# One fused transformer kernel, four places: the loading of the first weights, the clearing of the experts' rows, the order of an attention loop, and a product moved from ScalarE to VectorE

## The chip, the cores and the metric

The kernel runs on one core of one Trainium2 chip. Its time is the device time of one execution in microseconds; three executions gave 2548.23, 2547.07 and 2554.68 us, the median is 2548.23 us. TensorE multiplies matrices, VectorE (DVE), ScalarE (ACT) and GpSimd (POOL) work elementwise, SyncE (SP) only issues DMAs here. Each engine runs its own list of instructions in order and waits on semaphores for the others.

## The reference, cut to what matters

A token table is looked up for 64 x 64 = 4096 tokens of 256 features, and four blocks are added to it one after the other:

```python
h = tok(x)
h = h + attn0(layernorm(h))      # 16 heads, relative positions
h = h + ffn0(layernorm(h))       # 8 routed experts, 2 of them per token, and 2 shared ones
h = h + attn1(layernorm(h))      # 2 heads of 128, half of each rotated, causal
h = h + ffn1(layernorm(h))       # attention with 8 query and 2 key/value heads, then 8 experts, 2 per token
```

The last block quantises its weights, its keys and its values to 4 bits in groups of 128 and turns them back:

```python
def qgroup(w):
    w2 = w.reshape(-1, GS)
    wmax = jnp.max(w2, -1, keepdims=True)
    wmin = jnp.min(w2, -1, keepdims=True)
    scales = jnp.clip(wmax - wmin, 1e-05, None) / QMAX
    base = jnp.clip(jnp.round(-wmin / scales), 0.0, QMAX)
    wq = (jnp.clip(jnp.round(w2 / scales) + base, 0.0, QMAX) - base) * scales
    return wq.reshape(shp)
```

## The kernel before

The rows h stay in SBUF as 32 tiles of 128 tokens (TILES = 32, P = 128, U = 4 tiles to a chunk). The program is a row of phases with a barrier of all engines between them: `attn0`, `ffn0_attn1`, `block1` (first `block1_weights`, then the last attention), `route`, `experts`, `combine`. The change touches `ffn0_attn1` and `block1`.

**`ffn0_attn1`, weights.** SyncE loads three pieces of the last block's expert weights (L1477, through `ew.load`, L905), the router (L1479), and then for each of w1, w3 and w2 the eight routed and the two shared experts (L1481 to L1487). They are staged in memory that later pieces of the expert weights use, which is why SyncE waits at L1489 for the casts before it loads more. ScalarE waits for all six (L1617), casts all ten experts to a high f16 part (L1618, L1619), VectorE makes the low parts (L1783, L1785), and TensorE begins only then (L1918).

**Chunks.** A loop over 8 chunks of 4 tiles makes the shared experts (only R..E of the weights are read there), chooses the experts, and scatters the rows by expert. Then 39 tiles of 256 rows go through the routed experts (MTILES = 39).

**Expert weights of the last block** (class `ExpertWeights`, L840) are prepared beside all this: step j loads a piece, finds its extremes on VectorE (L945), rounds on ScalarE (L980), clips on GpSimd (L988, 9 of 14 groups) and VectorE (L995), scales on VectorE (L1004), and transposes on TensorE (L1015). Each step is cut in 6 parts, and one part stands at the end of each round of the loops.

**The attention loop** (L1585, L1693, L1829, L1967, one list for each engine) is a software pipeline written by hand. In round i each engine works for several tiles: `t = i - 2` means that this part is done for tile i - 2. i runs from -9 to 39. The parts of one tile, in their order:

- GpSimd gathers two rows of each token from the experts' results (L1598, t = i + 9), VectorE adds them to h and takes the layer norm's statistics (L1859, L1740, t = i + 6); every fourth round GpSimd makes the inverse deviations of a chunk (L1554, L1556), VectorE an offset (L1752); ScalarE makes the normalised rows (L1727, t = i + 1)
- TensorE transposes them ("ax", L1973, t = i), ScalarE and VectorE split them in a high and a low part (L1697, L1839)
- products for queries and keys ("aq") and values ("av", t = i - 1), copied by ScalarE (L1709, L1712); GpSimd's three products for the rotation (L1605 to L1609, t = i - 1), VectorE's sum of them (L1835, t = i - 2)
- transposes ("at", L1981, t = i - 2), ScalarE's copy (L1701), scores ("as", L1988, t = i - 3), VectorE's mask and maximum (L1844, L1848), ScalarE's exponentials (L1718, t = i - 3), VectorE's reciprocal of the sum (L1852, t = i - 4), GpSimd's product with it (L1589, t = i - 4)
- transposes of the probabilities ("ap", t = i - 5), product with the values ("ao", L2014, t = i - 6), its two parts (L1723, L1866), the output product ("ay", t = i - 7) and its sum into h (L1871)

Within a round, GpSimd's list is: product L1589, deviations, gathers, rotation, clips. PSUM has six banks in a ring for these parts; the ring's order is the list at L1400.

**Clearing.** The rows that the last block's experts will read must be zero where no token is put. At the end of the phase SyncE issues 39 DMAs of a zero tile (L1539), behind the last stores of expert weights, and waits for them.

**`block1`, the last attention**, is a pipeline too, over tiles t, with f = t + 2, n = t + 1, b = t - 1. For tile f ScalarE copies keys and values from PSUM (L2353), VectorE finds their extremes (L2416, L2417), the scale and its inverse (L2422 to L2426) and the limits (L2428 to L2435), ScalarE multiplies keys and values with the inverse scale, one instruction for each of the four heads, since its scale is one number for each partition:

```python
for i in range(2 * KVH):
    last = nc.scalar.activation(kv[:, f.k % 2, i, :], kv[:, f.k % 2, i, :], ACT.Copy,
                                scale=inv[:, f.k % 2, i:i + 1])
```

VectorE rounds and clips in two wide steps (`digits`, L2444, L2446) that wait for this. GpSimd takes the power of tile b (L2313), which waits for VectorE's L2491, then makes the sine and cosine parts of the queries (L2294, L2298), the products with the scale (L2323) and the same parts of the keys; VectorE's sum L2474 waits for them. In VectorE's list L2491 stands between the limits and `digits`.

## Time and profile before

| what | us |
|---|---|
| median of three runs | 2548.23 |
| the profiled execution | 2553.08 |
| its span (first to last instruction) | 2551.3 |
| `ffn0_attn1`, from its first DMA to the next phase's | 802.2 (417.13 to 1219.37) |
| in it, the first tile of the attention loop transposed and copied | 923.9 |
| the last attention's loop, about | 529 |

Busy over the span: TensorE 69%, VectorE 59%, GpSimd 54%, ScalarE 49%. These are means over stages with different limits, so the page's shares don't tell what a stage waits for. In the rows below, a timeline row is: start, duration, engine, line, operation, what is written and read, shape, and in brackets the idle time before it and what ended that. A row with x2 or x4 has several instructions in one. A group's row is: line, engine, operation, names, shapes, count, busy time in us, mean ns of one, idle time of the engine before them and what ended it. SPq is SyncE issuing a DMA. All times are from the start of the span.

### The profile page before, as it was taken

How to read it: one execution, taken by the hardware profiler on the slowest of the kernel's cores; microseconds unless marked ns; L12 is line 12 of the kernel's file. 1: busy time of each engine (PE TensorE's matmuls, PEld its weight loads, DVE VectorE, ACT ScalarE, POOL GpSimd, SP SyncE). 2: the span in 40 equal slices, each digit the busy share in tenths (PEclk: the TensorE clock that was granted, in tenths of full speed). 3: DMA queues.
4: the chain of work that ended last, by engine and by line, in shares of the span. 5: the costliest groups of instructions: out<-in, count | busy, mean ns of one | idle time of the engine just before them, and what ended most of it. 6: DMA issues, size and time to landing. Idle time of an engine off the chain costs nothing. (4 is left out here: it accounts for less than half of the span.)

```text
span 2551.3 us, 51047 instructions
## 1 busy us (share of the span) xinstructions
PE 1751.8 (69%) x16952; PEld 1336.8 (52%) x16953; DVE 1496.4 (59%) x3138; ACT 1261.0 (49%) x3129; POOL 1377.9 (54%) x1546
## 2 busy tenths in 40 slices
PE   3889983555547736675168888888207999999950
PEld 1567663333336624454036666666106888888840
DVE  3678761888976575563668888887302333333333
ACT  2577651466646735554236666666003444444420
POOL 5566452286744487751147887787372333333346
PEclk9899997767768868898579999999558999999975
DMA  3765643313445621104200000000227211111135
GB/s 118 189 171 155 172 105 110 103 62 113 164 160 192 198 90 34 66 17 164 75 7 1 1 1 1 1 1 1 103 99 286 77 41 37 37 41 41 33 127 154
DMA packets 150402, 226.43 MB, mean 89 GB/s; under 512 B 78288, under 2 KB 105168, under 8 KB 143696
## 3 DMA queue, kind: packets, MB, share of 16 engines
q1 hardware_dynamic: 125168, 165.87, 20.2%
q0 software_dynamic: 13824, 37.77, 4.6%
q10 hardware_dynamic: 11232, 20.45, 2.5%
q8 instruction: 107, 1.75, 0.3%
q14 instruction: 71, 0.58, 0.1%
HBM read 114.15 MB, written 109.90 MB: 88 GB/s over the span
## 5 line engine op out<-in xcount | busy, mean ns | idle before, releaser
L2804 POOL TENSOR_TENSOR ex_ul<-ex_u,ex_uh 128x256 f16<-128x256 f32 x273 | 183.3, 671 | 365.7 <-ACT ex_uh L2843 365.7
L2893 DVE SCALAR_TENSOR_TENSOR ex_u<-ex_silu,ex_scales,bank 128x256 f32<-128x256 f32 x273 | 131.1, 480 | 233.2 <-ACT ex_silu L2838 172.9
L988 POOL TENSOR_SCALAR ew_stage<-ew_stage,ew_lowest,ew_highest 128x128 f32<-128x128 f32 x216 | 189.5, 886 | 41.2 <-ACT ew_stage L980 30.6
L2843 ACT CAST ex_uh<-ex_u 128x256 f16<-128x256 f32 x273 | 110.7, 405 | 204.4 <-DVE ex_u L2893 192.9
L219 PE MATMUL bank<-ex_weights,ex_uh 128*128 x546 | 149.0, 273 | 23.7 <-POOL ex_ul L2804 23.6
L2838 ACT ACTIVATE ex_silu<-bank,ex_scales 128x256 f32<-128x256 f32 x273 | 129.3, 474 | 67.9 <-PE bank L221 65.7
L2957 PE MATMUL bank<-ex_xh,ex_weights 128*128 128x256 f16 x546 | 149.8, 274 | 8.4 <-SPq L2794 6.0
L2294 POOL TENSOR_TENSOR b_sin_part<-b_qkv,b_cos_sin 128x128 f32<-128x128 f32 (+1 forms) x128 | 135.2, 1076 | 28.7 <-ACT b_qkv L2353 26.2
L2958 PE MATMUL bank<-ex_xl,ex_weights 128*128 128x256 f16 x546 | 149.4, 274 | 0.0
L221 PE MATMUL bank<-ex_xh,ex_weights 128*128 128x256 f16 x546 | 149.4, 274 | 0.0
L220 PE MATMUL bank<-ex_xl,ex_weights 128*128 128x256 f16 x546 | 149.4, 274 | 0.0
L219 PE MATMUL bank<-ex_xh,ex_weights 128*128 128x256 f16 x546 | 149.4, 274 | 0.0
L220 PE MATMUL bank<-ex_weights,ex_uh 128*128 x546 | 149.0, 273 | 0.0
L221 PE MATMUL bank<-ex_weights,ex_ul 128*128 x546 | 148.8, 273 | 0.0
L1015 PE MATMUL bank<-ident,ew_stage 128*128 128x128 f32 x336 | 66.8, 338 | 114.3 <-DVE ew_stage L1004 84.6
L980 ACT ACTIVATE ew_stage<-ew_stage,ew_round,ew_inv_scale 128x128 f32<-128x128 f32 x336 | 138.1, 485 | 5.9 <-DVE ew_inv_scale L961 5.9
L436 POOL TENSOR_TENSOR a_s<-a_s,a_max 128x1024 f32<-128x1024 f32 x32 | 67.5, 2111 | 124.0 <-DVE a_max L568 124.0
L2343 ACT ACTIVATE b_s<-bank,b_minus_max 128x128 f32<-128x128 f32 x256 | 92.3, 393 | 77.8 <-DVE b_minus_max L2451 77.8
L480 ACT COPY a_qr<-bank 128x512 f32<-128x512 f32 x128 | 77.1, 703 | 91.0 <-PE bank L667 91.0
L1015 PEld LDWEIGHTS bank<-ident,ew_stage 128*128 128x128 f32 x336 | 48.8, 173 | 126.5 <-issue 88.2
L2298 POOL TENSOR_TENSOR b_qkv<-b_qkv,b_cos_sin 128x1024 f32<-128x1024 f32 x64 | 101.2, 1582 | 5.0
L2877 DVE TENSOR_TENSOR ex_xl<-bank,ex_xh 128x512 f16<-128x512 f32 x39 | 27.0, 692 | 127.0 <-ACT ex_xh L2829 127.0
(440 smaller groups left out, 6322.7 us busy)
## 6 DMA issues: line engine op xcount, KB each, us to landing
qr<-a_qr SPq DMA_DIRECT2D x32, 1024.0 KB, 4.8
ew_stage<-in_L_ffn_w SPq DMA_DIRECT2D x24, 896.0 KB, 6.1
wx<-ew_turned SPq DMA_DIRECT2D x8, 2240.0 KB, 10.4
ex_weights<-wx SPq DMA_DIRECT2D x8, 2240.0 KB, 8.6
a_srel<-qr SPq DMA_DIRECT2D x64, 256.0 KB, 4.8
f_xn<-routed_rows SPq DMA_DIRECT2D x39, 256.0 KB, 3.0
expert_rows_out<-f_silu_and_u SPq DMA_DIRECT2D x39, 256.0 KB, 2.3
expert_rows_in<-f_zero_rows SPq DMA_DIRECT2D x39, 256.0 KB, 3.1
```

The source lines that it names most:

```text
L219: nc.tensor.matmul(out, a[0], b[0], start=start, stop=False)
L220: nc.tensor.matmul(out, a[0], b[1], start=False, stop=False)
L221: return nc.tensor.matmul(out, a[1], b[0], start=False, stop=stop)
L980: self.core.nc.scalar.activation(x, x, ACT.Identity, bias=self.magic[:, :], scale=self.col(self.inv, j)[:, g:g + 1])\
L988: self.core.nc.gpsimd.tensor_scalar(x, x, self.col(self.lo, j)[:, g:g + 1], self.col(self.hi, j)[:, g:g + 1], ALU.max, ALU.min).then_inc(s ...
L1015: last = self.core.nc.tensor.transpose(bk.tile(job)[:, n * P:(n + 1) * P], self.st[:, j % self.SLOTS, g, :], self.core.ident[:, :])
L2294: nc.gpsimd.tensor_tensor(sin[:, :, f, :], src[:, :, 1 - f, :], rot[:, 1, f * 64:(f + 1) * 64].unsqueeze(1).to_broadcast([P, n, 64]), ALU. ...
L2804: nc.gpsimd.tensor_tensor(ul[:, j % SL, :], uu[:, j % SL, :], uh[:, j % SL, :], ALU.subtract)\
L2838: nc.scalar.activation(sil[:, j % SL, :], bk.tile(("p", j))[:, 0:MT], ACT.Silu, scale=sc[:, j // FB, j % FB:j % FB + 1])\
L2893: nc.vector.scalar_tensor_tensor(uu[:, j % SL, :], sil[:, j % SL, :], sc[:, j // FB, FB + j % FB:FB + j % FB + 1], bk.tile(("p", j))[:, MT ...
L2957: nc.tensor.matmul(sums, wq, xh[:, i, kd, :], start=True, stop=False)
L2958: nc.tensor.matmul(sums, wq, xl[:, i, kd, :], start=False, stop=False)
```

## The change

It has four parts. (1) The shared experts' weights are loaded first and alone, and cast and split first; the routed ones are loaded behind them, with semaphores of their own, and cast and split in chunk 0, between the chunk's own work and the second half of its part of the expert weights (on VectorE behind the statistics). The first three pieces of the last block's weights come last. (2) The 39 clearing DMAs are issued in the attention loop, each time a tile's first transposes are done. (3) The attention loop has one round more: the rotated sum, the transposes, the scores, the exponentials and all that follows are one round later, the parts stand in another order in each engine's list, queries and keys have three buffers instead of two, values seven instead of six. (4) In the last attention the four ScalarE instructions become one product on VectorE.

```diff
-                for j in range(3):
-                    ew.load(sp, j, bk, a)
                 sp.dma_start(str_[:, :, :], a["L0_ffn_router_w"].rearrange("(k p) n -> p k n", p=P)).then_inc(router, 16)
...
                 for i, n in enumerate(("w1", "w3")):
-                    sp.dma_start(st13[:, i, 0:R, :, :], a["L0_ffn_routed_" + n].rearrange("e (k p) n -> p e k n", p=P))\
-                        .then_inc(loaded, 16)
                     sp.dma_start(st13[:, i, R:E, :, :], a["L0_ffn_shared_" + n].rearrange("e (k p) n -> p e k n", p=P))\
                         .then_inc(loaded, 16)
...
                 pl.load(sp, a)
-                sp.wait_ge(w_done, 2)
+                for i, n in enumerate(("w1", "w3")):
+                    sp.dma_start(st13[:, i, 0:R, :, :], a["L0_ffn_routed_" + n].rearrange("e (k p) n -> p e k n", p=P))\
+                        .then_inc(routed_loaded, 16)
+                sp.dma_start(st2[:, 0:R, :], a["L0_ffn_routed_w2"].rearrange("e p n -> p e n")).then_inc(routed_loaded, 16)
+                for j in range(3):
+                    ew.load(sp, j, bk, a)
+                sp.wait_ge(routed_w_done, 2)
...
-                for j in range(first_later, ew.STEPS + 2):
-                    weights(j)
+                clears = 0
+                for i in range(a_first, a_last):
+                    if later_step(i)[1] == 0:
+                        weights(later_step(i)[0])
+                    if live(i):
+                        full(sp, "ax", i)
+                        for t in range(clears, (i + 1) * MTILES // TILES):
+                            sp.dma_start(a["rows_in"][t * MT:(t + 1) * MT, :].rearrange("(p b) d -> p (b d)", b=2), zero[:, :])\
+                                .then_inc(cleared, 16)
+                        clears = (i + 1) * MTILES // TILES
...
ScalarE, in chunk 0:
+                        if k == 0:
+                            act.wait_ge(routed_loaded, 3 * 16)
+                            nc.scalar.activation(flat(w13h[:, :, routed, :, :]), flat(st13[:, :, routed, :, :]), ACT.Copy, scale=WS)\
+                                .then_inc(routed_wh_done, 1)
+                            nc.scalar.activation(flat3(w2h[:, routed, :]), flat3(st2[:, routed, :]), ACT.Copy, scale=WS)\
+                                .then_inc(routed_wh_done, 1)
The ring of banks (TensorE runs a round in this order):
-            order += [(n, t) for n, t in (("ax", i), ("at", i - 2), ("as", i - 3), ("ap", i - 5), ("aq", i - 1), ("av", i - 1),
-                                          ("ao", i - 6), ("ay", i - 7)) if live(t)]
+            order += [(n, t) for n, t in (("ax", i), ("as", i - 4), ("ao", i - 7), ("ap", i - 6), ("at", i - 3), ("aq", i - 1),
+                                          ("av", i - 1), ("ay", i - 8)) if live(t)]
The last attention, ScalarE:
-                        after(act, d_small, f, 2)
-                        for i in range(2 * KVH):
-                            last = nc.scalar.activation(kv[:, f.k % 2, i, :], kv[:, f.k % 2, i, :], ACT.Copy,
-                                                        scale=inv[:, f.k % 2, i:i + 1])
-                        last.then_inc(d_quant_by.sem, 1)
The last attention, VectorE:
+                    v.tensor_tensor(x, x, by, ALU.mult).then_inc(d_quant.sem, 1)
                     after(dve, d_small, t, 6)
-                    after(dve, d_quant_by, t)
+                    after(dve, d_quant, t, 0)
                     v.scalar_tensor_tensor(x, x, ROUND, lo, ALU.add, ALU.max).then_inc(d_quant.sem, 1)
```

The new order in a round of the attention loop, from the diff: ScalarE "ax" high part (i), "ao" high part (i - 7), probabilities (i - 6), turned queries and keys (i - 3), exponentials (i - 4), queries, keys and values (i - 1), normalised rows (i + 1). VectorE: reciprocal (i - 5), rotated sum (i - 3), "ax" low part (i), mask and maximum (i - 4), "ao" low part (i - 7), gathered rows and statistics (i + 6), output (i - 8). GpSimd: product (i - 5), gathers (i + 9), rotation (i - 1), inverse deviations, clips. VectorE makes the routed low parts in chunk 0 behind the statistics, by the same two instructions as before on four fifths of the columns.

## Rows read from the trace of the kernel before

**Rows 1.** Timeline from the end of the first attention to chunk 0's first weights.
```profile
414.16 0.42 DVE L618 SCALAR_TENSOR_TENSOR h<-bank,h 128x256 f32<-128x256 f32 x1 [0.76 <-PE bank L221]
...
417.13 1.87 SPq L905 DMA_DIRECT2D ew_stage<-in_L_ffn_w  x3
...
440.56 4.47 ACT L1618 ACTIVATE f_w13h<-ew_stage 128x5120 f16<-128x5120 f32 x1 [12.60 <-DMA ew_stage<-in_L_ffn_shared_w]
...
447.38 5.48 DVE L1783 SCALAR_TENSOR_TENSOR f_w13l<-ew_stage,f_w13h 128x5120 f16<-128x5120 f32 x1
452.78 2.82 DVE L1785 SCALAR_TENSOR_TENSOR f_w2l<-ew_stage,f_w2h 128x2560 f16<-128x2560 f32 x1
...
476.06 2.01 DVE L945 TENSOR_REDUCE ew_max<-ew_stage 128x14 f32<-128x1792 f32 x1
```

**Rows 2.** The page's DMA issues: count, KB each, median us to landing.
```profile
ew_stage<-in_L_ffn_w SPq DMA_DIRECT2D x24, 896.0 KB, 6.1
```

**Rows 3.** Stretches: length, busy PE, PEld, DVE, ACT, POOL (instructions), PEclk, DMA, GB/s.
```profile
463.00:720.00 257.00, 139.80 (x864) 93.83 (x862) 221.61 (x576) 149.98 (x320) 175.35 (x191) 0.71 0.31 110
952.00:1113.00 161.00, 110.75 (x656) 78.14 (x657) 94.18 (x235) 89.17 (x254) 112.00 (x147) 0.86 0.14 44
1115.00:1169.00 54.00, 42.57 (x294) 30.86 (x294) 29.35 (x76) 33.37 (x95) 20.55 (x35) 0.97 0.01 3
```

**Rows 4.** Timeline of ScalarE: the "ax" copies of tiles 3, 23 and 31.
```profile
943.66 0.37 ACT L1697 CAST f_w13h<-bank 128x256 f16<-128x256 f32 x1
...
1114.82 0.37 ACT L1697 CAST f_w13h<-bank 128x256 f16<-128x256 f32 x1 [0.53 <-PE bank L1973]
...
1168.87 0.37 ACT L1697 CAST f_w13h<-bank 128x256 f16<-128x256 f32 x1
```

**Rows 5.** Groups of GpSimd by line, 952 to 1113 us, 19 rounds.
```profile
L1598 POOL DMA_INDIRECT f_silu_and_u<-expert_rows_out,f_packed_slots x37 | 37.6, 1016 | 8.6 <-issue 8.3
L988 POOL TENSOR_SCALAR ew_stage<-ew_stage,ew_lowest,ew_highest 128x128 f32<-128x128 f32 x27 | 24.9, 925 | 0.0
L1589 POOL TENSOR_TENSOR f_w2h<-f_w2h,a_rsum 128x256 f32<-128x256 f32 x19 | 14.6, 771 | 41.3 <-DVE a_rsum L1852 41.3
```

**Rows 6.** Groups of TensorE by line, 1115 to 1169 us, with idle time.
```profile
L1981 PE MATMUL bank<-ident,f_w13h 128*128 128x128 f32 x32 | 5.2, 286 | 6.7 <-DVE f_w13h L1835 6.7
...
L1973 PE MATMUL bank<-ident,f_xn 128*128 128x128 f32 x16 | 3.5, 301 | 4.8 <-ACT f_xn L1727 4.8
```

**Rows 7.** Timeline of the phase's end: SyncE's clearing, VectorE's last sum, next phase.
```profile
1185.08 30.50 SPq L1539 DMA_DIRECT2D expert_rows_in<-f_zero_rows  x39
...
1195.91 0.43 DVE L1871 SCALAR_TENSOR_TENSOR h<-bank,h 128x256 f32<-128x256 f32 x1 [0.59 <-PE bank L221]
...
1219.37 0.34 SPq L2063 DMA_DIRECT2D bw_g<-in_g_columns  x1
```

**Rows 8.** Timeline of one tile of the last attention, in order of time.
```profile
1501.40 1.58 DVE L2474 TENSOR_TENSOR b_qkv<-b_qkv,b_sin_part 128x1280 f32<-128x1280 f32 x1 [0.39 <-POOL b_qkv L2298]
...
1506.04 1.28 ACT L2377 ACTIVATE b_kv<-b_kv,b1kv_inv_scale 128x128 f32<-128x128 f32 x4 [0.34 <-DVE b1kv_inv_scale L2426]
1506.73 0.15 DVE L2491 TENSOR_SCALAR b_sum_squares_eps<-b_sum_squares 128x1 f32<-128x1 f32 x1
1506.95 0.55 POOL L2313 TENSOR_TENSOR b_rms<-b_sum_squares_eps,minus_half 128x1 f32<-128x1 f32 x1 [1.19 <-DVE b_sum_squares_eps L2491]
1507.42 0.69 DVE L2444 SCALAR_TENSOR_TENSOR b_kv<-b_kv,b1kv_lowest_highest 128x512 f32<-128x512 f32 x1 [0.55 <-ACT b_kv L2377]
1507.47 3.45 POOL L2294 TENSOR_TENSOR b_sin_part<-b_qkv,b_cos_sin 128x512 f32<-128x512 f32 x2
1508.15 1.64 DVE L2446 SCALAR_TENSOR_TENSOR b_kv<-b_kv,b1kv_lowest_highest 128x512 f32<-128x512 f32 x1
...
1511.00 2.41 POOL L2298 TENSOR_TENSOR b_qkv<-b_qkv,b_cos_sin 128x1024 f32<-128x1024 f32 x1
...
1516.45 1.58 DVE L2474 TENSOR_TENSOR b_qkv<-b_qkv,b_sin_part 128x1280 f32<-128x1280 f32 x1 [0.37 <-POOL b_qkv L2298]
```

More of the change, by code:

```diff
@@ L1444, in flat @@
         def flat(x):
-            return x.rearrange("p w e k n -> p (w e k n)")
+            return x.rearrange("p w e k n -> p w (e k n)")
+        shared, routed = slice(R, E), slice(0, R)
         def flat3(x):
@@ L1831, in _ @@
                         offset(CHUNKS + (i + 1) // U)
-                    t = i - 2
+                    t = i - 5
+                    if live(t):
+                        done(dve, s_ex, t, NH - 1)
+                        v.reciprocal(rc[:, t % 2, :], sm[:, t % 2, :]).then_inc(s_rc.sem, 1)
+                    t = i - 3
                     if live(t):
                         done(dve, s_ts, t, 2)
-                        v.tensor_tensor(qk[:, t % 2, :, 0:2 * ROT], tc[:, t % 2, :, :], ts[:, t % 2, :, :], ALU.add).then_inc(s_qr.sem, 1)
+                        v.tensor_tensor(qk[:, t % QB, :, 0:2 * ROT], tc[:, t % QB, :, :], ts[:, t % QB, :, :], ALU.add).then_inc(s_qr.sem, 1)
                     t = i
@@ L1848, in _ @@
                         v.tensor_reduce(nm[:, t % 2, :], sc[:, t % SB, :, :], AX.X, ALU.max, negate=True).then_inc(s_nm.sem, 1)
[L1849 removed]
+                    t = i - 7
                     if live(t):
[L1851 to L1852 removed]
+                        done(dve, s_oh, t, 0)
+                        v.tensor_tensor(flat3(aol[:, t % 2, :, :]), bank("ao", t)[:, 0:D], flat3(aoh[:, t % 2, :, :]), ALU.subtract)\
+                            .then_inc(bk.drained(("ao", t)), 1)
                     t = i + ADD_AHEAD
@@ L1975, in _ @@
                         mm.then_inc(bk.full(("ax", t)), 1)
-                    t = i - 2
-                    if live(t):
-                        done(pe, s_qr, t, 0)
-                        free(pe, "at", t)
-                        for h in range(2 * NH):
-                            mm = nc.tensor.transpose(bank("at", t)[:, h * P:(h + 1) * P], qk[:, t % 2, h, :], core.ident[:, :])
-                        mm.then_inc(bk.full(("at", t)), 1)
-                    t = i - 3
+                    t = i - 4
                     if live(t):
@@ L1990, in _ @@
                         mm.then_inc(bk.full(("as", t)), 1)
-                    t = i - 5
+                    t = i - 7
+                    if live(t):
+                        out(pe, "ap", t)
+                        out(pe, "av", t)
+                        free(pe, "ao", t)
+                        for h in range(NH):
+                            mm = nc.tensor.matmul(bank("ao", t)[:, h * P:(h + 1) * P], av[:, t % VB, h * DH:(h + 1) * DH],
+                                                  pt[:, t % 2, h, :], start=True, stop=True)
+                        mm.then_inc(bk.full(("ao", t)), 1)
+                    t = i - 6
                     if live(t):
@@ L1997, in _ @@
                         mm.then_inc(bk.full(("ap", t)), 1)
+                    t = i - 3
+                    if live(t):
+                        done(pe, s_qr, t, 0)
+                        free(pe, "at", t)
+                        for h in range(2 * NH):
+                            mm = nc.tensor.transpose(bank("at", t)[:, h * P:(h + 1) * P], qk[:, t % QB, h, :], core.ident[:, :])
+                        mm.then_inc(bk.full(("at", t)), 1)
                     t = i - 1
@@ L2007, in _ @@
                             mm.then_inc(bk.full((n, t)), 1)
-                    t = i - 6
-                    if live(t):
-                        out(pe, "ap", t)
-                        out(pe, "av", t)
-                        free(pe, "ao", t)
-                        for h in range(NH):
-                            mm = nc.tensor.matmul(bank("ao", t)[:, h * P:(h + 1) * P], av[:, t % VB, h * DH:(h + 1) * DH],
-                                                  pt[:, t % 2, h, :], start=True, stop=True)
-                        mm.then_inc(bk.full(("ao", t)), 1)
-                    t = i - 7
+                    t = i - 8
                     if live(t):
```

107 lines of the change are left out of this document (53 added, 54 removed).

## The prediction

> **What bounds the kernel now.** I read the timeline of SyncE's queue first, for the borders of the phases, then the busy time by stretch, then the groups by line and single steps of the timeline. The change touches four stretches, and each has its own limit.
>
> The start of the second phase waits for data. The last instruction of the first attention ends at 414.58, the new phase begins at 417.13, so a phase border costs 2.55 us [rows 1]. All weights are loaded before anything is cast: ScalarE gets its first weights at 440.56, after 12.6 us idle and more before that, and VectorE ends the low parts at 455.60 [rows 1]. Behind that border VectorE is busy in 221.6 of 257 us (86%), against 139.8 for TensorE [rows 3]: there, what VectorE does is what the stretch lasts.
>
> The attention loop of this phase is bound by no engine. From tile 3 to tile 23 a step takes (1114.82 - 943.66)/20 = 8.56 us, and from 23 to 31 6.76 us [rows 4]. GpSimd is the fullest engine with 112.0 of 161 us [rows 3], but it sat idle for 41.3 us before the product with the inverse row sum, waiting for VectorE's reciprocal [rows 5]. The cause is in the order by hand: rotation on GpSimd, sum of the parts on VectorE, transposes and scores on TensorE, maximum and reciprocal on VectorE and the product on GpSimd all stand in one round, the product ahead of the gathers and of the next rotation. The loop goes round a chain, not round an engine.
>
> The end of the phase is a DMA tail. VectorE is done at 1196.34, but 39 clearing DMAs, issued from 1185.08 for 30.5 us, hold SyncE, and the next phase begins at 1219.37 [rows 7].
>
> In the last attention a tile takes 1516.45 - 1501.40 = 15.05 us [rows 8]. The chain is one of VectorE and GpSimd: L2474 to L2491 on VectorE (5.5 us), then on GpSimd the power L2313, the two sine parts L2294, L2298, the scaled keys and values, and back to L2474, which waited 0.39 us for it. VectorE's own way round (L2444, L2446, maxima, ScalarE's exponentials, L2464) has those 0.39 us to spare.
>
> **The change, part by part.**
>
> *Weights.* Only the shared experts' share (2 of 10) is now loaded and cast first: 3 DMAs of 256 KB against 2.7 MB of expert weights and 3 MB of routed ones ahead of it. With the router's two they are issued by about 421, and a DMA of weights lands 6.1 us after its issue [rows 2]: 427. A fifth of the casts is 0.9 + 0.5 us on ScalarE, of VectorE's 5.48 + 2.82 us [rows 1] 1.7. So VectorE comes free at about 430.4 instead of 455.60: 25.2 us won. The other four fifths, 0.8 x (5.48 + 2.82) = 6.6 us, now stand on VectorE in chunk 0, where it is the limit [rows 3]. ScalarE's share lies in time in which it waits for VectorE. The first expert weights, used at 476.06 [rows 1], will be wanted at 451; they and all the others had landed by 440.56, when the casts began [rows 1], and the bytes are the same. The fourth load, now behind the routed casts, is 11 us later, and used two steps on: nothing. Net -18.6 us (bounds -22 and -14: landing 3 us off either way).
>
> *Clearing.* The 39 DMAs are issued beside the loop, paced by TensorE's first transposes of each tile. SyncE has nothing else there but the stores, and a gather is issued three rounds ahead of its use, so I cost them at nothing; without that cover, each would delay a gather by under 1 us. The border then comes 2.55 us after the last instruction instead of 23.0: -20.5 us (bounds -22 and -17, if the scales and the last store, issued at the loop's end, land last).
>
> *The pipeline.* Every part in a round now takes what the round before made: the reciprocal (t = i-5) comes first on VectorE, the scores come straight behind TensorE's first transposes, the sum of the rotated parts has a round of slack. The queues moved past each other are ScalarE's exponentials, now ahead of the copies of queries, keys and values, which hold GpSimd's rotation; GpSimd does its product and 2.3 us of gathers first, so that is covered. What is late next is GpSimd itself: 161 us less 41.3 idle over 19 rounds is 6.3 us a round [rows 5]. That is the floor; today's 8.56 is the ceiling. I take 7.0, nearer the floor, since one round in six has 3.5 us of extra clips and scaling on VectorE, and since more overlap means more clashes of VectorE and GpSimd: 20 x 1.56 = -31 us. Behind the gathers TensorE is next: 54 us less 11.5 us idle over 8 rounds is 5.3 us [rows 3, 6]; I take 5.6: -9 us. The inverse deviation moved behind the gather adds 2.5 us once, and one more round of draining 2.5. Sum -35 us (bounds -50 and -5).
>
> *The product.* ScalarE's four instructions, 1.28 us a tile [rows 8], and VectorE's wait of 0.55 for them go. VectorE gets one product of 128x512, two inputs in SBUF. The nearest row is L2444, the same shape: 0.69 us [rows 8]. By the order it starts right behind L2491, which is just when GpSimd starts L2313. These two engines get in each other's way: L2446, the same shape again, takes 1.64 us beside GpSimd's sine parts [rows 8], 0.95 more. From 1506.95 on they alternate without a gap: power, L2444, sine, L2446, sine. The product is one more link, put in ahead. If GpSimd's power can start while the product runs, nothing is lost; if all is held up, 0.69. I take 0.5 a tile, as the power (0.55) and the product can overlap a little at their ends, and 29 tiles have both: +14.5 us (bounds 0 and +20; a flip of the order is a rival).
>
> This is what the Trainium skill, "SBUF — State Buffer", section "Who interferes with whom", states: a VectorE instruction with two SBUF inputs and a GpSimd instruction that reads SBUF exclude each other for the whole instruction. It speaks against this part. By it the product costs its full 0.69 a tile.
>
> **Sum**: -18.6 - 20.5 - 35 + 14.5 = -59.6 us against the profiled execution's 2553.1 (span 2551.3): 2493.5. The median of the runs is 4.9 lower, 2548.2: 2489.
>
> **Rivals.**
> 1. *The loop keeps a chain* (0.20). ScalarE's exponentials wait in the same round for VectorE's maximum, and hold the copies, the normalised rows and with them TensorE's next transposes. If that, with VectorE's long rounds, keeps a round near 8.2, the pipeline gives 10 instead of 35: 2514. Against it: the ring is shorter than today's chain, which takes 6.76 us a round where there are no gathers [rows 4].
> 2. *The product costs nothing* (0.13): GpSimd's power runs beside it, the 0.39 and 0.55 us of waiting absorb the rest: 2474.
> 3. *Exclusion for whole instructions* (0.12): the power waits for the product, and L2444 for the power: 29 x 0.69 = +20: 2494. It is the Trainium skill's rule, "SBUF — State Buffer", "Who interferes with whom"; the 1.64 us of L2446 agree with it.
> 4. *The order flips* (0.07): a sine part slips in ahead of L2444, and L2298 (2.41 us [rows 8]) ahead of L2496. Then the maxima come 2.5 us later, less 0.39: 2.1 a tile, +61: 2535.
> 5. *Slower* (0.03): one mechanism, the same clash at its worst. The product takes 1.64, L2444 grows by 0.95, L2496 stands behind 2.41, less 0.55 and 0.39: 4.1 a tile, +118, and 2592. It decides from 2.6 us a tile on, where it has eaten the other 74.
>
> My forecast itself has 0.45. All but the last are faster by more than 0.3% (7.6 us, about what a measurement of this kernel tells from none). The range leaves out the last two and the far end of the first: from a loop at its floor with a free product (2459) to a chained loop with the full price, the weights and the clearing 4 us short (2528).
>
> **What would show it.** VectorE's first set-up behind the weights at 430; the fourth instruction group of chunk 0 longer by 6.6 us; the next phase 2.6 us after VectorE's last sum. In the loop GpSimd's idle time before the product under 10 us, steps of 7.0. In the last attention the product at 0.69, L2313 ending 0.5 later after L2491 than today's 0.62, a tile at 15.55. It is wrong if the loop's steps stay over 8, if the tile takes under 15.1 or over 16, or if SyncE's border still waits for a DMA.

## The result and the profile after

The changed kernel takes 2455.76 us (median of 4 runs, 2451.11 to 2461.06) where the kernel before takes 2548.05: a ratio of 0.963, 95% interval 0.961 to 0.966, 92 us less. The forecast was 2489, with a range of 2459 to 2528. The direction was right; the gain was half as large again as forecast, and the time lies 3 us under the range.

The profiled execution has a span of 2449.3 us, 102.0 less than the one of before. To see where they went, take the stretches of the timeline one by one, each from its own start, so that what an earlier stretch won doesn't blur a later one. The "ax" copy is ScalarE's copy of a tile's first transposes, which marks the tile's place in the attention loop; the border is the time from VectorE's last sum to the next phase's first DMA:

| stretch | before | after | difference | forecast |
|---|---|---|---|---|
| first attention, to the first DMA of `ffn0_attn1` (no line of it changed) | 417.1 | 408.1 | -9.1 | 0 |
| from there to the first "ax" copy of the loop | 506.8 | 485.2 | -21.5 | -18.6 |
| attention loop, tiles 0 to 3 | 19.8 | 10.2 | -9.6 | not costed |
| tiles 3 to 23 | 171.2 | 140.3 | -30.8 | -31 |
| tiles 23 to 31 | 54.1 | 44.1 | -10.0 | -9 |
| last "ax" copy to VectorE's last sum | 27.5 | 23.4 | -4.1 | +5 |
| that sum's end to the next phase | 23.0 | 4.3 | -18.7 | -20.5 |
| `block1` and all behind it | 1331.9 | 1333.7 | +1.8 | +14.5 |

**The start of the phase**, the timeline of the changed kernel (as in [rows 1]):

```profile
405.08 0.42 DVE L618 SCALAR_TENSOR_TENSOR h<-bank,h 128x256 f32<-128x256 f32 x1 [0.76 <-PE bank L221]
408.05 0.39 SPq L1482 DMA_DIRECT2D f_stage_router<-in_L_ffn_router_w  x1
...
414.02 1.06 ACT L1629 ACTIVATE f_w13h<-ew_stage 128x1024 f16<-128x1024 f32 x1 [2.04 <-DMA ew_stage<-in_L_ffn_shared_w]
...
415.73 1.22 DVE L1801 SCALAR_TENSOR_TENSOR f_w13l<-ew_stage,f_w13h 128x1024 f16<-128x1024 f32 x1
416.86 0.68 DVE L1803 SCALAR_TENSOR_TENSOR f_w2l<-ew_stage,f_w2h 128x512 f16<-128x512 f32 x1
...
447.26 4.39 DVE L1827 SCALAR_TENSOR_TENSOR f_w13l<-ew_stage,f_w13h 128x4096 f16<-128x4096 f32 x1
451.57 2.29 DVE L1829 SCALAR_TENSOR_TENSOR f_w2l<-ew_stage,f_w2h 128x2048 f16<-128x2048 f32 x1
```

VectorE ends the shared low parts at 417.54, 9.5 us behind the first DMA; before it was 38.5. That is 29.0 us won, not 25.2. The two routed steps, 6.6 us together, stand in chunk 0 without a wait ahead of them, as costed.

**The loop**: timeline of ScalarE's "ax" copies for tiles 0, 3, 23 and 31 (as [rows 4]), then GpSimd's groups by line from 900 to 1040 us (as [rows 5]):

```profile
893.29 0.35 ACT L1715 CAST f_w13h<-bank 128x256 f16<-128x256 f32 x1
...
903.49 0.37 ACT L1715 CAST f_w13h<-bank 128x256 f16<-128x256 f32 x1
...
1043.83 0.37 ACT L1715 CAST f_w13h<-bank 128x256 f16<-128x256 f32 x1 [0.53 <-PE bank L1998]
...
1087.93 0.37 ACT L1715 CAST f_w13h<-bank 128x256 f16<-128x256 f32 x1
```

```profile
L1607 POOL DMA_INDIRECT f_silu_and_u<-expert_rows_out,f_packed_slots x43 | 44.2, 1028 | 9.9 <-issue 9.0 <-DVE h L1888 0.3
...
L1600 POOL TENSOR_TENSOR f_w2h<-f_w2h,a_rsum 128x256 f32<-128x256 f32 x18 | 11.4, 635 | 4.5 <-DVE a_rsum L1859 4.5
L1614 POOL TENSOR_TENSOR f_w13l<-f_w13h,a_cos_sin 128x128 f32<-128x128 f32 x21 | 10.1, 482 | 2.5 <-ACT f_w13h L1737 2.1
```

A step takes (1043.83 - 903.49)/20 = 7.02 us and then 5.51, against 7.0 and 5.6 forecast. GpSimd's idle time ahead of its product with the inverse row sum fell from 41.3 us to 4.5: the wait at which the old loop could be recognised is gone, and nothing took its place.

The mark at tile 3 needs care. While the loop fills, one step is long: ScalarE waits in it for the transposed queries and keys ("at") of the first tile. That part now stands one round later, so the long step is no longer the one to tile 3 but the one to tile 4. ScalarE's timeline, first of the kernel before, then of the changed one:

```profile
939.16 0.59 ACT L1701 COPY f_w13l<-bank 128x512 f32<-128x512 f32 x1 [7.05 <-PE bank L1981]
...
951.94 0.35 ACT L1697 CAST f_w13h<-bank 128x256 f16<-128x256 f32 x1
```

```profile
912.87 0.59 ACT L1727 COPY f_w13l<-bank 128x512 f32<-128x512 f32 x1 [9.01 <-PE bank L2030]
...
917.96 0.35 ACT L1715 CAST f_w13h<-bank 128x256 f16<-128x256 f32 x1
```

The "ax" copy of tile 4 is the row at 951.94 and at 917.96. So the steps to tiles 3 and 4 took 11.9 and 8.3 us and now take 2.7 and 14.5. From tile 0 to 4 the loop gained 3.4 us (28.0 to 24.7), not 9.6, and from tile 4 to 23 it gained 37.0 (162.9 to 125.9), which is 6.62 us a step instead of 8.57. The 7.02 is a mean over one step of 14.5 and nineteen of 6.62.

The granted clock of TensorE, as a mean over a stretch, rose with it: 0.86 to 0.95 from tile 4 to 23, 0.97 to 1.00 from 23 to 31, 0.94 to 1.00 behind that. What part of the shorter steps is owed to it is looked at below.

**The end of the phase**, timeline of VectorE's last sum and of SyncE (as [rows 7]):

```profile
1099.20 0.33 SPq L912 DMA_DIRECT2D wx<-ew_turned  x1
1099.58 0.43 SPq L1551 DMA_DIRECT2D expert_scales<-ew_scales_kept  x1
...
1110.88 0.42 DVE L1895 SCALAR_TENSOR_TENSOR h<-bank,h 128x256 f32<-128x256 f32 x1 [0.59 <-PE bank L221]
1115.59 0.33 SPq L2088 DMA_DIRECT2D bw_g<-in_g_columns  x1
```

**One tile of the last attention**, in order of time (as [rows 8]; L2462 is the new product, L2465 and L2467 the two wide steps behind it, L2337 the power, L2318 the sine parts):

```profile
1397.26 1.58 DVE L2495 TENSOR_TENSOR b_qkv<-b_qkv,b_sin_part 128x1280 f32<-128x1280 f32 x1 [0.37 <-POOL b_qkv L2322]
...
1402.58 0.15 DVE L2512 TENSOR_SCALAR b_sum_squares_eps<-b_sum_squares 128x1 f32<-128x1 f32 x1
1402.64 0.68 DVE L2462 TENSOR_TENSOR b_kv<-b_kv,b1kv_inv_scale 128x512 f32<-128x512 f32 x1
1402.81 0.93 POOL L2337 TENSOR_TENSOR b_rms<-b_sum_squares_eps,minus_half 128x1 f32<-128x1 f32 x1 [1.19 <-DVE b_sum_squares_eps L2512]
1403.43 0.69 DVE L2465 SCALAR_TENSOR_TENSOR b_kv<-b_kv,b1kv_lowest_highest 128x512 f32<-128x512 f32 x1
1403.71 3.21 POOL L2318 TENSOR_TENSOR b_sin_part<-b_qkv,b_cos_sin 128x512 f32<-128x512 f32 x2
1404.16 1.64 DVE L2467 SCALAR_TENSOR_TENSOR b_kv<-b_kv,b1kv_lowest_highest 128x512 f32<-128x512 f32 x1
...
1407.00 2.41 POOL L2322 TENSOR_TENSOR b_qkv<-b_qkv,b_cos_sin 128x1024 f32<-128x1024 f32 x1
...
1412.45 1.58 DVE L2495 TENSOR_TENSOR b_qkv<-b_qkv,b_sin_part 128x1280 f32<-128x1280 f32 x1 [0.38 <-POOL b_qkv L2322]
```

The tile takes 15.19 us instead of 15.05. The product takes its 0.68 us, and the power beside it takes 0.93 instead of 0.55. But the two sine parts behind it take 3.21 instead of 3.45 [rows 8]. The first wide step ended 0.64 us after they had begun (1508.11 against 1507.47) and now ends 0.41 us after (1404.12 against 1403.71): it lies 0.23 us less beside them. From the power's start to the end of L2322 it is 6.60 us, where before it was 6.46: +0.14, and the whole difference of the tile. The forecast had +0.5.

### The profile page after: what moved, and what is told of

It reads as the page before. It is cut to its first block and busy times, and to the rows that moved or that the text cites. A ratio compares the mean times of both kernels' runs of the same rounds, so it can differ in the third digit from the quotient of the medians.

```text
span 2449.3 us, 50956 instructions
## 1 busy us (share of the span) xinstructions
PE 1721.9 (70%) x16952; PEld 1316.3 (54%) x16953; DVE 1517.8 (62%) x3172; ACT 1223.3 (50%) x3003; POOL 1394.4 (57%) x1546
## 5 line engine op out<-in xcount | busy, mean ns | idle before, releaser
L219 PE MATMUL bank<-ex_weights,ex_uh 128*128 x546 | 149.0, 273 | 23.8 <-POOL ex_ul L2825 23.6
L2318 POOL TENSOR_TENSOR b_sin_part<-b_qkv,b_cos_sin 128x128 f32<-128x128 f32 (+1 forms) x128 | 130.3, 1038 | 25.0 <-ACT b_qkv L2377 22.5
L2322 POOL TENSOR_TENSOR b_qkv<-b_qkv,b_cos_sin 128x1024 f32<-128x1024 f32 x64 | 100.3, 1568 | 5.0
## 6 DMA issues: line engine op xcount, KB each, us to landing
wx<-ew_turned SPq DMA_DIRECT2D x8, 2240.0 KB, 10.3
```

The source lines that it names most:

```text
L219: nc.tensor.matmul(out, a[0], b[0], start=start, stop=False)
L2318: nc.gpsimd.tensor_tensor(sin[:, :, f, :], src[:, :, 1 - f, :], rot[:, 1, f * 64:(f + 1) * 64].unsqueeze(1).to_broadcast([P, n, 64]), ALU. ...
```

## The experiments

Twelve kernels were run. This table holds what the readings below rest on, each a difference of two rows of that kernel's timeline, as in the table above ("tile" is a tile of the last attention, mean of ten in the middle of the loop). Times are medians; the ratio is to the kernel before, on the same chip, with its 95% interval.

| kernel | time | ratio | to first "ax" | 0 to 3 | 3 to 23 | 23 to 31 | to last sum | border | tile |
|---|---|---|---|---|---|---|---|---|---|
| before | 2548.1 | 1 | 506.8 | 19.8 | 171.2 | 54.1 | 27.5 | 23.0 | 15.05 |
| changed | 2455.8 | 0.963 (0.961 to 0.966) | 485.2 | 10.2 | 140.3 | 44.1 | 23.4 | 4.3 | 15.20 |
| a_only | 2490.9 | 0.977 (0.975 to 0.979) | 510.4 | 10.1 | 140.4 | 45.9 | 23.4 | 23.2 | 15.04 |
| b_only | 2526.9 | 0.991 (0.988 to 0.994) | 507.4 | 19.8 | 171.4 | 54.2 | 27.5 | 4.2 | 15.04 |
| c_only | 2524.3 | 0.990 (0.988 to 0.992) | 483.0 | 19.6 | 171.1 | 54.2 | 27.5 | 23.1 | 15.05 |
| d_only | 2548.3 | 1.0005 (0.9992 to 1.0018) | 509.5 | 19.9 | 171.4 | 54.1 | 27.5 | 23.0 | 15.20 |
| abc | 2452.6 | 0.964 (0.962 to 0.965) | 486.2 | 10.1 | 140.0 | 44.3 | 23.4 | 4.3 | 15.04 |
| eps_early | 2497.4 | 0.981 (0.979 to 0.983) | 488.0 | 10.7 | 141.9 | 45.9 | 23.4 | 4.3 | 16.54 |
| eps_early_no_product | 2476.5 | 0.973 (0.972 to 0.975) | 488.5 | 10.3 | 140.0 | 44.3 | 23.4 | 4.3 | 15.95 |
| product_early | 2460.6 (one run) | | 485.9 | 10.0 | 140.4 | 45.9 | 23.4 | 4.3 | 15.46 |
| one_link | 2523.3 (one run) | | 508.2 | 19.8 | 150.9 | 51.8 | 27.4 | 22.1 | 15.05 |
| exp_behind_copies | 2458.9 (one run) | | 486.0 | 10.0 | 140.9 | 47.1 | 23.6 | 4.3 | 15.20 |
| clear_first | 2459.3 (one run) | | 493.0 | 10.5 | 134.8 | 44.3 | 23.4 | 4.3 | 15.04 |
| deviation_first | 2445.1 | 0.960 (0.958 to 0.962) | 487.6 | 10.6 | 134.5 | 43.2 | 23.4 | 4.3 | 15.04 |

### Each part of the change alone

Four kernels, each the kernel before with one part of the diff: the order of the loop with its buffers (a_only), the clearing (b_only), the weights (c_only), the product (d_only).

> The kernel before with the new pipeline alone (order, rounds, buffers; clearing, weights and product as before). Theory: all of the gain from the first transposed tile of the attention loop to the last sum (50.4 + 4.1 us in the changed kernel) comes from the order alone: steps of 7.0 us from tile 3 to 23 and 5.5 from 23 to 31, GpSimd under 6 us idle before its product, 2494 us. Rival: part of it comes from elsewhere (queues emptied by the other parts); then this kernel gains only the 35 us that I forecast or less, 2513 or more. The clearing DMAs at the end still hold the border for 20 us or more by both.

Measured: 10.1, 140.4 and 45.9 us in the loop and 23.4 behind it, the stretches of the changed kernel within 2 us, in a kernel whose other parts are the old ones. So all of the loop's gain comes with the new order (and the buffers that it needs). That includes the 3.4 us up to tile 4 and the 4.1 in the emptying of the loop, from the last "ax" copy to the last sum, for which the forecast had no gain. The rival falls.

The clock rises here too, to 0.93 from tile 4 to 23 and 0.96 from 23 to 31. The kernels allow three comparisons. From tile 23 to 31 the kernels with the new order take 45.9 us where the clock is 0.96 (a_only, eps_early, product_early) and 44.1 to 44.3 where it is 1.00 (changed, abc, eps_early_no_product, clear_first), so 1.6 to 1.8 of the 10.0 us go with the clock. In the emptying one_link has 1.00 and the old 27.4 us, so none of the 4.1 does. From tile 4 to 23 no kernel has the old order at the new clock, and its share is open; between the new kernels 0.93 (abc) and 0.96 (eps_early_no_product) give the same 125.5 us.

> The kernel before with the clearing alone moved into the loop. Theory: nothing in the loop is longer (7.90 us a tile from 0 to 31, within 0.1), and the border falls from 23.0 to under 3 us, since the old, slower end of the loop gives the last store of weights time to land: 2528. In the changed kernel it was 4.3 us, by this theory because the last store had not landed. Rival: the border is 4.3 us here too, as the clearing DMAs themselves are what it waits for: 2530. Second rival: the 10 MB of zeros delay the gathers, and the loop is longer by 5 us or more: 2533.

Measured: the loop is as long as before, so the zeros beside it cost nothing there; the second rival falls. The border is 4.2 us, as the first rival said, and its reason doesn't hold either. The timeline of this kernel:

```profile
1151.31 13.59 SPq L1541 DMA_DIRECT2D expert_rows_in<-f_zero_rows  x4
1179.46 0.33 SPq L912 DMA_DIRECT2D wx<-ew_turned  x1
1179.83 0.44 SPq L1545 DMA_DIRECT2D expert_scales<-ew_scales_kept  x1
...
1191.13 0.42 DVE L1876 SCALAR_TENSOR_TENSOR h<-bank,h 128x256 f32<-128x256 f32 x1 [0.60 <-PE bank L221]
1195.78 0.33 SPq L2068 DMA_DIRECT2D bw_g<-in_g_columns  x1
```

The last zeros are issued 26 us ahead of the end of VectorE's last sum, and the trace has the last store and the scales landed at 1186.2 and 1186.4, 5 us ahead of it. No DMA is under way when the sum ends, and it is still 4.2 us to the next phase.

The traces show what the border waits for, and it is no DMA. At the end of a phase each engine has a DRAIN instruction in its sequencer, ahead of the barrier. Here are GpSimd's and VectorE's at the end of the second phase in the changed kernel, then at the end of the first attention in the kernel before (durations in ns, then first and last start in us):

```profile
L1479 POOLq DRAIN  x1: 7927/7927/7927, 1106.4 to 1106.4; - x1
L1479 DVEq DRAIN  x1: 458/458/458, 1110.9 to 1110.9; - x1
```

```profile
L381 POOLq DRAIN  x1: 3412/3412/3412, 412.5 to 412.5; - x1
L381 DVEq DRAIN  x1: 464/464/464, 414.2 to 414.2; - x1
```

GpSimd's ends last: at 1114.37 in the changed kernel, 3.07 us behind VectorE's last sum, and at 415.95 behind the first attention, 1.36 us behind it. The next phase's first DMA follows 1.2 us later in both. That holds in all fourteen profiles: GpSimd's DRAIN takes 3.41 us at the first border and 7.93 at the second, and the next phase begins 1.2 us behind its end (at the second border in the nine kernels whose clearing DMAs don't stand at the end). In three profiles VectorE's last sum behind the first attention came later against it, and that border was 1.9 to 2.5 us instead of 2.55, with the same 1.2. So 4.3 against 2.55 is the longer DRAIN. Why it takes 7.93 us in one place and 3.41 in the other is open.

> The kernel before with the weights alone (shared experts first, routed casts in chunk 0). Theory: VectorE begins its set-up 29 us sooner after the border and chunk 0 is 6.5 us longer, so the first tile of the attention loop comes 21.5 to 22.5 us sooner and all that follows is as before: 2526. Rival (my forecast): 18.6 us, 2529.5. The two are told apart in the trace by the time from the border to the first transposed tile, 506.8 us before.

Measured: 483.0 us to the first "ax" copy, 23.8 less than in the profile of before. This stretch differs by a few us between executions: over the five kernels with the old weights it is 506.8 to 510.4 (mean 508.5), over the eight with the new ones and the clearing in the loop or at its end 483.0 to 488.5 (mean 486.3). The weights bring 22.2 us by the means. The theory holds, and the forecast's 18.6 was 3.6 us short.

> The kernel before with the product alone on VectorE. Theory: a tile takes 15.19 us instead of 15.05, as the power on GpSimd takes 0.93 instead of 0.55 us beside the product, but the two sine parts behind it 0.24 less, since one wide step of VectorE less runs beside them: +4 us, 2552. Rival (my forecast): 15.55 us a tile, +14.5, 2562. Second rival: the 15.19 of the changed kernel belong to the other parts; then the tile takes 15.05 here.

Measured: 15.20 us a tile, and a time that can't be told from that of before. The theory holds. My +0.5 a tile is refuted with the other three parts absent, so it was not they that hid it.

The four parts add up: in the stretches -48.6 - 4.1 (order), -18.8 (clearing), -22.2 (weights) and +3.1 (31 steps of the last attention, 15.11 against 15.01 in the mean of all) make -90.6, against -92.9 in the same stretches of the changed kernel's profile. By the medians of the runs the four alone give 99 us and the changed kernel 92, with intervals of 3 to 8 us on each.

### The product: where it stands decides what it costs

abc is the changed kernel with the product back on ScalarE.

> The changed kernel with the product back on ScalarE. Theory (the product costs 0.14 us a tile): a tile of the last attention takes 15.05 us again, the kernel is 3 to 4 us faster than the changed one, about 2452, and a run can hardly tell them apart. Rival (my forecast): it gains 14 us, 2441.

Measured: 15.04 us a tile and 2452.6 us; the intervals of the two ratios overlap. The rival falls: the product costs about 3 to 4 us, not 14.

product_early puts the product ahead of the addition of eps (indices left out here and below):

```
 v.reciprocal(inv, sc)
+v.tensor_tensor(x, x, by, ALU.mult)
 v.scalar_tensor_tensor(base, mn, -1.0, inv, ALU.mult, ALU.mult)
 ...
 v.tensor_scalar(ms, ssq, D * EPS, None, ALU.add)
-v.tensor_tensor(x, x, by, ALU.mult)
```

> The changed kernel with the product right behind the inverse scale, ahead of the limits and of the addition that GpSimd's power waits for. Theory: here nothing hides it: GpSimd waits 0.69 us longer, the power still lies beside a wide step (0.93 us), and a tile takes 15.7 to 15.9 us. Rival (the product costs nothing wherever it stands, since VectorE's wait of 0.55 for ScalarE is gone): 15.2.

Measured: 15.46 us, between the two. Its timeline:

```profile
1411.66 0.69 DVE L2448 TENSOR_TENSOR b_kv<-b_kv,b1kv_inv_scale 128x512 f32<-128x512 f32 x1
...
1412.95 0.14 DVE L2513 TENSOR_SCALAR b_sum_squares_eps<-b_sum_squares 128x1 f32<-128x1 f32 x1
1413.07 0.69 DVE L2466 SCALAR_TENSOR_TENSOR b_kv<-b_kv,b1kv_lowest_highest 128x512 f32<-128x512 f32 x1
1413.79 0.69 DVE L2468 SCALAR_TENSOR_TENSOR b_kv<-b_kv,b1kv_lowest_highest 128x512 f32<-128x512 f32 x1
```

```profile
1413.17 0.99 POOL L2337 TENSOR_TENSOR b_rms<-b_sum_squares_eps,minus_half 128x1 f32<-128x1 f32 x1 [1.79 <-DVE b_sum_squares_eps L2513]
1414.14 2.88 POOL L2318 TENSOR_TENSOR b_sin_part<-b_qkv,b_cos_sin 128x512 f32<-128x512 f32 x2
```

GpSimd waits 1.79 us for the addition instead of 1.19, 0.60 more where 0.69 was expected. But both of VectorE's wide steps behind it now begin before the sine parts do (one 0.10 us ahead of the power, one beside it) and take 0.69, and the sine parts take 2.88 instead of 3.21. So part of the 0.60 comes back: what VectorE does beside the power no longer meets the sine parts.

eps_early moves that addition the other way, six instructions earlier, to where its input is just ready and GpSimd would otherwise wait for it. eps_early_no_product does the same in abc:

```
 v.tensor_tensor(sc, mx, mn, ALU.subtract)
+nc.vector.tensor_scalar(ms, ssq, D * EPS, None, ALU.add)
 v.tensor_scalar(sc, sc, 1e-5, 1 / QMAX, ALU.max, ALU.mult)
 ...
-nc.vector.tensor_scalar(ms, ssq, D * EPS, None, ALU.add)
```

> The changed kernel, with VectorE's addition of eps to the sum of squares put five instructions earlier, behind the first of the scales (its input is there by then). GpSimd's power then need not wait 1.19 us for it. Theory A: GpSimd's chain gets 1.2 us shorter, VectorE's own way round has 0.38 us to spare, so the tile takes 14.8 us: -11 us. Theory B: the sine parts now start 1.2 us sooner and run beside all three wide steps of VectorE instead of one; the product or the first step takes 1.64 instead of 0.69, VectorE has only 0.38 to spare, and the tile takes 15.5 or more: +10 us.

> The same earlier addition in the kernel with the product on ScalarE. ScalarE's product ends when it ended before (0.66 us behind the addition's old place), so VectorE's two wide steps come when they came. Theory A: 14.7 us a tile, the fastest of all versions, about 2442. Theory B: the first wide step lies beside the sine parts and takes 1.64 instead of 0.69; then 15.5 or more.

Measured: GpSimd's wait for the addition is gone, as meant, and the kernels are 42 and 24 us slower than the changed kernel and abc. The sign of theory B holds in both, and the loss is larger than its numbers (16.54 and 15.95 us a tile). Its place is only half right: it named a wide step, and in both kernels two steps on 4 and 8 elements pay first. The timeline of eps_early, VectorE and then GpSimd:

```profile
1406.73 0.15 DVE L2515 TENSOR_SCALAR b_sum_squares_eps<-b_sum_squares 128x1 f32<-128x1 f32 x1
...
1407.72 0.17 DVE L2453 TENSOR_SCALAR b1kv_base<-b1kv_base 128x4 f32<-128x4 f32 x1
1407.92 1.13 DVE L2455 TENSOR_SCALAR b1kv_base<-b1kv_base 128x4 f32<-128x4 f32 x1
1409.09 1.19 DVE L2457 TENSOR_TENSOR b1kv_lowest_highest<-b1kv_round_and_most,b1kv_base 128x8 f32<-128x8 f32 x1
1410.20 0.68 DVE L2465 TENSOR_TENSOR b_kv<-b_kv,b1kv_inv_scale 128x512 f32<-128x512 f32 x1
1410.99 2.65 DVE L2468 SCALAR_TENSOR_TENSOR b_kv<-b_kv,b1kv_lowest_highest 128x512 f32<-128x512 f32 x1
```

```profile
1407.20 0.55 POOL L2337 TENSOR_TENSOR b_rms<-b_sum_squares_eps,minus_half 128x1 f32<-128x1 f32 x1
1407.72 2.53 POOL L2318 TENSOR_TENSOR b_sin_part<-b_qkv,b_cos_sin 128x512 f32<-128x512 f32 x2
1410.34 2.76 POOL L2322 TENSOR_TENSOR b_qkv<-b_qkv,b_cos_sin 128x1024 f32<-128x1024 f32 x1
```

GpSimd's power takes its 0.55 again and the sine parts 2.53, less than in any other kernel. It is VectorE that pays. A step on four elements of each partition, 0.17 us (median) in the changed kernel, takes 1.13; the next one, on eight, 1.19 for 0.17; one wide step 2.65 for 0.69. They add 3.9 us to VectorE's list. Later steps that GpSimd no longer meets give some 2 back (the second wide step takes 0.69 for 1.64, the normalised rows 0.48 for 1.48), and what is left is more than the 0.38 that VectorE had to spare. This is the mechanism of my fourth rival (the other engine's instruction slips in ahead), reached by another edit.

The Trainium skill, "SBUF — State Buffer", section "Who interferes with whom", says that the two engines share a pair of ports which one of them holds for a whole instruction, that "Issue order, not op shape, decides who blocks", and that tensor_scalar is among the operations that can take part. This trace agrees: 0.17 us became 1.13 for four elements, and the two sine parts end at 1409.03 and 1410.26, the two small VectorE steps beside them at 1409.06 and 1410.28. They wait for the end of the GpSimd instruction, whatever their own size.

### The loop: which links mattered

one_link is the kernel before with one link of its chain given a round of slack:

```
 ring: ("ap", i - 5), ("ao", i - 6), ("ay", i - 7)  ->  ("ap", i - 6), ("ao", i - 7), ("ay", i - 8)
 GpSimd, product: t = i - 4  ->  t = i - 5
 VectorE, reciprocal: t = i - 4, behind the maximum  ->  t = i - 5, first in the round
```

It also has the round more and the seventh buffer for values that this needs.

> The kernel before, with GpSimd's product, VectorE's reciprocal (now first in its round) and all behind them one round later; rotation, scores and exponentials in their old places and order. Theory: the chain went through the reciprocal that GpSimd sat waiting for (41.3 us), so this link alone gives most of the gain: 7.2 us a tile or less from tile 3 to 23, GpSimd idle under 10 us before the product. Rival: the rest of the chain (rotation, sum, transposes, scores, copies of the next queries, all in one round) is nearly as long; steps stay over 8 us and GpSimd waits at another instruction instead, for ScalarE's copy of the queries.

Measured: 7.54 us a step from tile 3 to 23 (150.9), so 20.3 of the 30.8 us; 6.48 behind it, 2.2 of 10.0; and nothing in the first three steps and in the emptying. That is short of the theory's 7.2, and GpSimd's 11.0 us of idle time are just over its 10; the rival's 8 us were too many. GpSimd's groups from 940 to 1090 us:

```profile
L1589 POOL TENSOR_TENSOR f_w2h<-f_w2h,a_rsum 128x256 f32<-128x256 f32 x18 | 11.6, 644 | 11.0 <-DVE a_rsum L1835 11.0
L1605 POOL TENSOR_TENSOR f_w13h<-f_w13h,a_cos_sin 128x128 f32<-128x128 f32 x20 | 9.3, 463 | 14.1 <-ACT f_w13h L1709 13.9
```

Each side had a part. The one link carries two thirds of the gain from tile 3 to 23. Behind it the next chain shows at once, as the rival said: GpSimd waits 14 us for ScalarE's copy of the queries, which stands behind rotation, sum, transposes and scores of one round. In the changed kernel that wait is 2.5 us. The other third comes with what else the new order has: the slack of the rotated sum and of the scores, TensorE's order, the third buffer of queries and keys. These were not tried one by one; ScalarE's order was:

exp_behind_copies is the changed kernel with ScalarE's exponentials at their old place, behind the copies of queries, keys and values.

> The changed kernel with ScalarE's exponentials behind its copies of queries, keys and values, their old order. Theory: with a round of slack everywhere the order inside ScalarE's round matters little: 7.0 to 7.2 us a tile from tile 3 to 23. Rival: the exponentials, late by the two copies, delay the normalised rows or the reciprocal of the next round; 7.5 or more.

Measured: 7.04 us a step, no difference. From tile 23 to 31 it is 47.1, 3.0 us more than in the changed kernel at the same granted clock of 1.00 (the 45.9 of a_only and product_early stand at 0.96). So the order inside ScalarE's round matters little where there are gathers, which is where the theory was asked, and costs 0.4 us a step behind them. This is one run.

clear_first issues all 39 clearing DMAs at once ahead of the loop, in abc.

> The kernel with new pipeline, clearing and weights and the old product (2452), with all 39 clearing DMAs issued at once before the attention loop. Theory on the border: it is 4.3 us long whatever the clearing does, since these DMAs ended long before; a property of this border. Rival: it falls to 2.6 us, that of the border before. Theory on the DMA queues: 10 MB in one go (39 issues, about 30 us) hold the gathers of the first tiles, so the first transposed tile comes 10 to 20 us later; spread over the loop they cost nothing.

Measured: the border is 4.3 us again, with the zeros long gone. SyncE issued them from 868.0 to 899.2, and the first "ax" copy comes 6.8 us later than in abc, less than expected, and 5.2 us of it come back in the next stretch, most of them (4.6) in the one step to tile 4. Up to the last "ax" copy that leaves 2.0 us; the one run took 2459.3 us against 2452.6. So clearing in one go costs little more than clearing beside the loop, and the clearing DMAs are not what makes the border 4.3.

deviation_first asks about that step to tile 4, 14.4 us in abc. It is abc with GpSimd's inverse deviations back ahead of the gathers instead of behind the rotation:

```
+if i % U == 2 and live(i + 2):
+    rstd(CHUNKS + (i + 2) // U)
 t = i + GATHER_AHEAD
 ...
-if i % U == 2 and live(i + 2):
-    rstd(CHUNKS + (i + 2) // U)
```

> The kernel with new pipeline, clearing and weights, and the old product (2452.6), with GpSimd's inverse deviations back ahead of its gathers. Theory: the one long step of the new loop (14.4 us before tile 4) comes in part from them: they stand behind two gathers and the rotation, VectorE waits 2.2 us for them, and with them the copies of the next rotated tile. Put first they make that step some 3 us shorter and leave the others as they are: 2449, the fastest version. Rival: they delay the gathers and the rotation by 1.3 us in every fourth round, as in the old loop, and what the first round gives is given back: 140 us again from tile 3 to 23.

Measured: 134.5 us from tile 3 to 23, 6.73 a step, and 43.2 behind it; 2445.1 us and a ratio of 0.960, the fastest version. The step to tile 4 is 12.4 us, 2.0 shorter. The steps to tiles 8, 12, 16 and 20, each behind another chunk's deviations, are shorter too, by 0.9 to 2.6 us (7.1 in all), and those between give 3.7 back. So the time is near the theory's, and the place only in part: it is the later chunks too. The step to tile 4 is weak evidence by itself, since clear_first shortens it by 4.6 us with the deviations where abc has them. From tile 4 to 23 deviation_first gains 3.4 us on abc and clear_first 0.6, at clocks of 0.99, 0.93 and 0.96. The ratio's interval (0.958 to 0.962) overlaps a little with that of the changed kernel (0.961 to 0.966) and not with abc's; the 5.4 us in the loop are read in one profile each.

## Why the prediction was right or wrong

**Weights: mechanism right, term too small.** -18.6 forecast, -22.2 measured by the means, just past its bound of -22. I let the load of the router and the shared experts be issued by 3.9 us behind the phase's first DMA and land 6.1 later, the time of DMAs of 896 KB; the last of the three, of 256 KB, was issued by 2.5, and the cast began 3.5 us behind that, at 6.0. The 6.6 us in chunk 0 came as costed, and the first wait for expert weights did not appear.

**Clearing: mechanism right, 2 us too much.** The border fell to 4.3, not to the 2.55 of [rows 1], inside the bounds. I took one border's price for another's. That the last store holds it, the reason in my bounds, is refuted by b_only; the 1.7 us more are GpSimd's DRAIN, 7.93 us here and 3.41 there.

**Pipeline: the chain right, the sum wrong.** GpSimd's idle time ahead of the product is under 10 us, steps are far under 8, and the first rival (a chain that stays) falls: floor and cause hold. The step that failed is this term's sum. It was -35; by the stretches it was -54.4, past its own bound of -50, and that is 20 of the 33 us that the forecast missed. Three things in it were wrong. (1) The step was taken at 7.0, with 0.7 over the floor of 6.3 for clips and clashes; from tile 4 to 23 it was 6.62. That the mean from tile 3 to 23 is 7.02 is luck: it holds the one step of 14.5 us in which the loop fills, which in the old loop stood ahead of tile 3. (2) The sum had nothing for the steps ahead of tile 3, and up to tile 4 the loop gained 3.4 us. With (1) this makes 9.4 us up to tile 23, and 1.0 more lie behind it. (3) It added 5 us for one more round of draining and the moved deviations, and the emptying got 4.1 us shorter, 9.1 in all. One more round did not cost a round: one_link has it too and empties in the old 27.4 us. What makes the emptying shorter is neither that one link nor the clock (one_link) nor ScalarE's order (exp_behind_copies); which of the other lags it is stays open. The deviations did cost something inside the loop, 5.4 us by deviation_first, where I had 2.5.

**Product: sign right, size wrong.** +14.5 forecast, +3 to 4 measured. The power was held up by 0.38 of the product's 0.68 us, near what I took. What I missed is the other side of the same clash: the power ends later, so the first wide step, which began 0.05 us ahead of the sine parts, now begins 0.28 us ahead of them and lies 0.23 us less beside them, and they take 0.24 us less. I had costed the new meeting and not the meeting that it ends. The third rival (exclusion for whole instructions, +0.69 a tile) describes what held the power up, and misses the price for the same reason; the power also begins 0.17 us into the product, so no more than 0.51 of its 0.68 us could be lost. The rival of a free product (2474) came nearest on this term.

**The profiled executions.** 9.1 of the 102 us between the two profiles lie in the first attention, which the change doesn't touch. Over the fourteen profiles of this study the phase behind it began between 407.3 and 417.1 us, with old and new parts mixed. The profile of before was at the slow end of this. The forecast was made against the median, so this is not in its error: in the stretches that count it was 92.9 us against 59.6. Of the 33 us, 20 are the pipeline's, 13 the product and what stands behind it, 3 the weights, and -2 the border.

## What to carry to other kernels

When a part of a software pipeline is moved by a round, the long steps of its filling move too: measure a stretch between marks that have the same work behind them before and after (here tile 4, not tile 3), or a mean hits by luck. Cost the emptying as well; here it got shorter with a round more. Where two engines hold each other up, a moved instruction has two prices, the meeting that it makes and the one that it ends; read both engines' rows between the same two points before and after. Before an engine gets its input earlier, look at what it will then run beside, since the wait may be what keeps the two apart (here 42 us). Price a stretch from its own start, as one profiled execution of the same instructions differed from another by 10 us before the change began. And where a border between phases waits for no DMA, look at the sequencers' DRAIN instructions.

## What the hardware showed that was not expected

- VectorE's step on 128x4 numbers took 1.13 us instead of 0.17, when GpSimd's 128x512 products had begun first, and one on 128x512 took 2.65 instead of 0.69 beside its 128x1024 product; GpSimd's two 128x512 products took 2.53 in that order and 3.21 to 3.45 when VectorE was ahead. The small steps ended 0.02 to 0.03 us behind the GpSimd products that they stood beside.
- GpSimd's DRAIN at a phase's end took 3.41 us behind the first attention and 7.93 behind the second phase, in all fourteen profiles, with no DMA under way in b_only; the next phase began 1.2 us behind its end. The border was 2.55 us there (1.9 to 2.5 in three profiles) and 4.2 to 4.3 here. What sets the two durations is open.
- The new order of the loop gave 44.1 to 44.3 us from tile 23 to 31 at a granted clock of 1.00 and 45.9 at 0.96.
- The phase behind the same first attention began at 407.3 to 417.1 us in fourteen profiles.
